# Graph attention with gathered rows: six slots in place of four

**Profile.** The page is one execution under the profiler, slowest core; times in us unless marked ns, Lnnn a source line. Parts: engine busy times, 40 slices in busy tenths (PEclk is TensorE's granted clock), DMA queues, the critical chain, the costliest instruction groups (busy, mean ns, idle before and its releaser), DMA issues. The chain is left out here.

```text
span 3830.7 us, 53672 instructions
## 1 busy us (share of the span) xinstructions
PE 3008.8 (79%) x13256; PEld 2238.5 (58%) x13257; DVE 1814.9 (47%) x3478; ACT 862.0 (23%) x1462; POOL 2057.2 (54%) x2020
## 2 busy tenths in 40 slices
PE   5377888888888852799960898899999988649991
PEld 4255556666666642466640677788888864425551
DVE  5466676666666674011137444444444554511114
ACT  5100000000000022323210232323322224612320
POOL 0577777777675327222210777777777730543230
PEclk9688888888888865899985999999999999769996
DMA  4455555454443225222234555555555420332226
GB/s 151 129 149 160 148 145 147 146 145 141 121 130 111 68 95 186 95 87 73 86 131 136 163 158 154 158 151 154 155 151 148 146 57 2 129 132 84 86 83 218
DMA packets 313359, 489.08 MB, mean 128 GB/s; under 512 B 55129, under 2 KB 213146, under 8 KB 312986
## 3 DMA queue, kind: packets, MB, share of 16 engines
q0 software_dynamic: 95232, 263.59, 23.0%
q1 hardware_dynamic: 199592, 194.23, 16.3%
q10 hardware_dynamic: 18388, 29.78, 2.3%
HBM read 404.97 MB, written 82.42 MB: 127 GB/s over the span
## 5 line engine op out<-in xcount | busy, mean ns | idle before, releaser
L808 POOL DMA_INDIRECT room<-h_table,src_idx x784 | 853.8, 1089 | 311.0 <-issue 234.9
L1975 POOL DMA_INDIRECT em_msg<-xn_table,src_idx x784 | 772.5, 985 | 361.0 <-issue 240.4
L1031 PE MATMUL at_ps<-room,at_member 128*128 128x264 f32 x2336 | 672.8, 441 | 32.5 <-DVE at_member L822 17.6
L1031 PEld LDWEIGHTS at_ps<-room,at_member 128*128 128x128 f32 x2336 | 478.7, 214 | 167.1 <-DVE room L915 44.4
L2056 PE MATMUL em_psa<-em_msg,em_member 128*128 128x256 f32 x2336 | 520.3, 379 | 1.8 <-DVE acc L2006 1.8
L2056 PEld LDWEIGHTS em_psa<-em_msg,em_member 128*128 128x128 f32 x2336 | 443.8, 190 | 62.5 <-DVE acc L2006 2.2
L2049 PE MATMUL em_pse<-em_We,em_attr_t 128*128 128x256 f32 x1552 | 366.1, 390 | 63.0 <-DVE em_msg L2000 62.9
L2000 DVE TENSOR_TENSOR em_msg<-em_pse,em_msg 128x1024 f32<-128x1024 f32 x196 | 230.8, 1219 | 331.6 <-DMA em_msg<-xn_table,src_idx 331.5
L2102 ACT ACTIVATE em_msg<-em_msg 128x1024 f32<-128x1024 f32 x196 | 207.3, 1058 | 709.8 <-DVE em_msg L2000 702.6
L2049 PEld LDWEIGHTS em_pse<-em_We,em_attr_t 128*128 128x128 f32 x1552 | 294.3, 195 | 112.4 <-DVE em_msg L2000 74.1
L1749 POOL DMA_INDIRECT y_table<-room,m0e_dest x112 | 107.4, 959 | 326.9 <-DVE room L1770 321.6
(11 more groups left out here) (368 smaller groups left out, 3603.8 us busy)
## 6 DMA issues: line engine op xcount, KB each, us to landing
at_dst_row<-dst_flat SPq DMA_DIRECT2D x98, 512.0 KB, 5.1
em_attr<-in_edge_attr_dram SPq DMA_DIRECT2D x97, 512.0 KB
room<-x_sorted SPq DMA_DIRECT2D x57, 516.0 KB, 3.4
room<-h_table,src_idx POOLq DMA_INDIRECT x784
at_resets<-reset_flat SPq DMA_DIRECT2D x784, 8.0 KB
m0c_rows<-y_table ACTq DMA_DIRECT2D x7, 1792.0 KB, 8.0
em_msg<-xn_table,src_idx POOLq DMA_INDIRECT x784
m1c_rows<-y_table ACTq DMA_DIRECT2D x7, 1792.0 KB, 10.8
```

The costliest lines, as they stand in the source:

```text
L808: pool.indirect_dma_start(msg[:, s, j, :], None, mem.h_table[:, :], bass.IndirectOffsetOnAxis(ap=mem.src_idx[:, c:c + 1].bitcast(u32), axi ...
L1031: ins = nc.tensor.matmul(ps_a[:, which, 0:MSG], member[which][:, j, :], msg[:, s, c, :], start=(j == 0), stop=False)
L1975: pool.indirect_dma_start(msg[:, s, j, :], None, mem.xn_table[:, :], bass.IndirectOffsetOnAxis(ap=mem.src_idx[:, c:c + 1].bitcast(u32), ax ...
```

**Timings so far.**

- profiled execution, its own time: 3832.47 us
- its span: 3830.7 us
- PE busy: 3008.8 us (79%)
- VectorE (DVE) busy: 1814.9 us (47%)
- GpSimd (POOL) busy: 2057.2 us (54%)
- gathers of attention, POOL: 784, 853.8 us busy, 1089 ns each
- first and last gather start at: 136.2 and 1292.4 us
- products of attention, PE: 2336, 672.8 us busy, 441 ns each

**Computes.**

```python
h = jnp.einsum('nf,fhd->nhd', x, W)
a_src, a_dst = jnp.sum(h * att_src, -1), jnp.sum(h * att_dst, -1)
e = leaky_relu(a_src[src] + a_dst[dst], 0.2)
e_exp = jnp.exp(e - segment_max(e, dst)[dst])
alpha = e_exp / (segment_sum(e_exp, dst)[dst] + 1e-16)
out = segment_sum(h[src] * alpha[:, :, None], dst)
x = x + relu(out.reshape(N, -1) + bias)
```

**Modification.** There are six slots. The first four stay in `room`, whose size and place are as before; two lie in a new buffer, `beside`, so `msg` is now a list of six views. The loop bodies are unrolled six times, the loop turns `(49 - 3 - 1) // 6 = 7` times instead of 11, and 7 steps instead of 5 are written out behind it. GpSimd waits for step k-6. There are six `landed` semaphores, and `use_of`, which counts the uses of buffers of two, follows the slot count.

```diff
-SLOTS = 4
+SLOTS, ROOM_SLOTS = 6, 4
...
-        msg = mem.room[:, :].rearrange("p (s c f) -> p s c f", s=SLOTS, c=SC)
+        in_room = mem.room[:, :].rearrange("p (s c f) -> p s c f", s=ROOM_SLOTS, c=SC)
+        beside = sb("beside", [P, SLOTS - ROOM_SLOTS, SC, MSG])
+        msg = [in_room[:, s, :, :] if s < ROOM_SLOTS else beside[:, s - ROOM_SLOTS, :, :] for s in range(SLOTS)]
...
-            return msg[:, s, :, :].rearrange("p c (h w) -> p h c w", w=HW)[:, :, :, HD]
+            return msg[s].rearrange("p c (h w) -> p h c w", w=HW)[:, :, :, HD]
...
-            return 2 * i + s // 2 + 1
+            return SLOTS // 2 * i + s // 2 + 1
...
-                    pool.indirect_dma_start(msg[:, s, j, :], None, mem.h_table[:, :],
+                    pool.indirect_dma_start(msg[s][:, j, :], None, mem.h_table[:, :],
...
-        mem.room = sb("room", [P, SLOTS * SC * MSG])
+        mem.room = sb("room", [P, ROOM_SLOTS * SC * MSG])
```

More of the change, by code:

```diff
@@ L913, in weigh @@
                 dve.wait_ge(weighted, k + 1)
-                part = msg[:, s, quarter * HC:(quarter + 1) * HC, :].rearrange("p c (h w) -> p (c h) w", w=HW)
+                part = msg[s][:, quarter * HC:(quarter + 1) * HC, :].rearrange("p c (h w) -> p (c h) w", w=HW)
                 nc.vector.tensor_tensor(part[:, :, 0:HD], part[:, :, 0:HD],
@@ L1030, in products @@
                     c = p * CB + j
-                    ins = nc.tensor.matmul(ps_a[:, which, 0:MSG], member[which][:, j, :], msg[:, s, c, :], start=(j == 0), stop=False)
+                    ins = nc.tensor.matmul(ps_a[:, which, 0:MSG], member[which][:, j, :], msg[s][:, c, :], start=(j == 0), stop=False)
                 return ins
```

**Estimate beforehand.** Gathers were taken to bound attention from 130 to 900 us, then slower consumers, with TensorE setting the end. Slots gain nothing; fewer loop turns take 3 to 6 us at most from 3838: 3836 us, range 3826 to 3847.

**Effect.** Change in run time: +0.76%.

The kernel with six slots takes 3866.94 us (median of 8) against 3838.43 us, a ratio of 1.0076 (95% interval 1.0065 to 1.0087): 28.5 us slower.

The account below looks back on a forecast made before the run.

Parts of the forecast that it names:

- the body, half as long again on every engine, is fetched with more stalls, a further 3 us in each of some four turns, 3850 us: Attention loop, turns the gathers don't hide: fetching the longer body stalls 3 us more each, 3850 us; chance of slower 0.13.
- the loop turns 7 times instead of 11, a gain of 3 to 6 us: Attention loop's jumps back: VectorE idles about 3 us at each; fewer after 900 us save 3 to 6 us at most.
- from 130 to 900 us the gathers are the bound, and a jump there is swallowed by the wait for rows: Attention before 900 us: GpSimd gathers back to back, VectorE waits 36.9 us for rows, so shorter jumps gain nothing.
- the two slots remove most of GpSimd's 68.4 us of waiting for slots, and nobody gains by it: Attention from 900 us: most of 68.4 us off-path idle goes, last gather some 40 us earlier, TensorE sets the end.

**Why the prediction was wrong.**

The forecast was no change, 3836 us, in a range of 3826 to 3847 us. Measured were 3866.94 us against 3838.43 us, 28.5 us slower.

**The main cause.** The number of buffers sets the unrolling of the loops, and with six steps instead of four TensorE's loop body is fetched again at every turn, where the shorter one was not. At each of the six jumps back TensorE idled 3.8 to 6.8 us with nothing to wait for, 33.1 us together, where the loop of four had idled at most 0.7 us; TensorE's program queue (q8 on the page) brought 92 packets instead of 34. With TensorE's steps written out without a loop, and the six slots kept, the kernel took 3835.53 us (before, timed beside it: 3839.7). With the four slots kept and TensorE alone in a loop of eight, it took 3863.15 us, with four gaps of 6.4 to 7.5 us. With six slots and TensorE's body of six steps shortened from some 106 KB to some 90 KB by leaving matmuls out (estimates from the packets that 40 written-out steps added), the gaps for no releaser disappeared, and so did the fetching: 36 packets.

**The step that failed.** The forecast's sum holds one term for the loops, fewer turns on VectorE, a gain of 3 to 6 us, and puts TensorE's loop at nothing. The runs showed 33.1 us of new gaps there and 28.5 us lost.

**Step: the body, half as long again on every engine, is fetched with more stalls, a further 3 us in each of some four turns, 3850 us.** This was my way to the slower side, with 13% of the chances, and it is the mechanism that happened, mis-sized twice. The 3 us came from VectorE's gap at its own jump, which the change hardly touched (about 3 us each both times). TensorE's gap was 5.5 us on average and had been nil. And it was not four turns but all six. What should have raised the chance: I read the jump on VectorE alone. TensorE showed none, and its program queue was silent from 253 to 1250 us, while a packet of the other program queue (q14) started 2.1 to 2.4 us ahead of every one of VectorE's ten gaps. VectorE's 3 us were thus already the price of a loop that is fetched again, and it had nothing more to lose; TensorE's loop still fitted, and had.

**Step: the loop turns 7 times instead of 11, a gain of 3 to 6 us.** The direction was right for VectorE. Its gaps for no releaser at the scores went from 7, 20.5 us, to 5, 15.6 us, and with those that the profile puts down to landed rows, from ten at the returns, 29.0 us, to six, 18.6 us. What they are worth alone was not measured, and it was outweighed on the engine that I had not looked at.

**Step: from 130 to 900 us the gathers are the bound, and a jump there is swallowed by the wait for rows.** The bound ended earlier. I had averaged one long window; within it the last wait for landed rows is at 668.5 us, and from 690 to 900 us VectorE's waits at the scores hold none, and GpSimd waits for no slot either: the consumers already ran slower than the gathers, with slots still in hand. Of the first three gaps, 12.8 us, 8.6 us had arrived at step 20. Of the last three, 20.3 us, all arrived: the delay grew from 8.6 to 29.0 us by step 38.

**Step: the two slots remove most of GpSimd's 68.4 us of waiting for slots, and nobody gains by it.** The first half held: the wait fell to 22.0 us, and the last gather started 30.9 us earlier (some 40 us were forecast). That nobody gains by it is not shown, since the phase ended later by the stalls. With TensorE written out in both, six slots took 3835.53 us and four 3840.24 us by medians, ratios to the kernel before of 0.9985 (0.9975 to 0.9995) and 0.9994 (0.9983 to 1.0005). This gain of 4.7 us is that of the two slots and of VectorE's fewer turns together, and it lies within the 3 to 6 us foreseen for the turns alone.

**Fetching at the jump back.** TensorE's program came in packets of 16.4 KB, and each of the twelve jumps back that went with fresh packets, in three kernels, cost 3.8 to 7.5 us. At each, one packet started 2.5 to 2.9 us ahead of the first operation; what filled the 1.3 to 4.8 us of the gap before that packet is not shown. The Trainium skill, "Runtime: NRT & Kernel Launch", section "Instruction fetch mechanics", states that an engine's instruction memory is refilled in blocks of 16 KiB, and that a branch taken to a place outside the window held forces a fetch before execution goes on. For TensorE the traces agree with both, with the numbers just given. The packets of the queue that serves VectorE are of 8.2 KB (0.93 MB / 113), half such a block. The same section of the Trainium skill has 128 KiB for TensorE and speaks of a window of 2 pages. There the measurements differ and decide: bodies of 70 KB and of about 90 KB, far over two such pages, were jumped back over with nothing fetched, and one of 106 KB, under 128 KiB, was fetched again at every turn.

**Left open.** Why 106 KB did not fit. Each return brought nine packets, 148 KB, for a body of 106 KB (58 more packets, less some 4 for four more steps in the program, over six returns), and two or three of them start between 7.1 us ahead of the first operation after the jump and 3.1 us behind it. That looks as if blocks behind the end of the loop are fetched ahead, and push out its top; this is argued, not shown. The 106 KB are themselves an estimate: a return brought nine packets with six steps in the body, eleven with eight and fifteen with twelve, one packet more for each step, by which six steps in a loop would be 98 KB. Of the 31.8 us between the two profiled spans, 26.4 us are there at the last step of attention; the other 5.4 us lie behind it, where the six kernels with no work left out differ by up to 9 us among themselves (2507 to 2516 us from the last scores to the end).

**What to carry to other kernels.**

A buffer count that also sets the unrolling changes two things, and the second one has to be costed by itself: look on each engine at the first instruction after the jump back for idle time that nothing ends, and at the packets of the instruction queues inside the loop. An engine that shows neither has a body that fits, even where another engine already pays at its jumps; if it is near the critical path, lengthening its body can cost several us a turn, and the remedies are a shorter body, or on that engine no loop at all, which here fetched more and cost nothing that could be measured. Before calling a stretch bound by one engine, find the last wait on that engine in it, not the sum over the stretch.

**What the runs showed of the hardware that I had not expected.**

- A loop of TensorE of 70 KB or about 90 KB (estimates) ran with its instruction queue silent for 850 to 1000 us; one of 98 to 106 KB was fetched anew each turn. The jump of the fetched one cost 3.8 to 7.5 us (twelve jumps in three kernels), whether the body had six, eight or twelve steps.
- Straight-line fetching was free: one packet of 16.4 KB about every 22 us, and no gap over 0.34 us for no releaser at the same operation.
- VectorE paid 2.7 to 3.5 us at its jumps whether its loop held four steps or six, with a packet of 8.2 KB on a program queue other than TensorE's starting 2.1 to 2.4 us ahead of each gap. Its loop was fetched anew each turn in both kernels, so its gaps told nothing of those of TensorE.
